# One PSUM bank moved from the first-pass scores to the second-pass scores of an attention kernel

**Profile.** One profiled execution on the slowest core, in us unless ns is written; L12 is line 12 of the kernel. 1 busy time (PEld: TensorE's weight loads), 2 busy tenths in 40 slices (PEclk: granted clock), 3 DMA queues, 4 the chain that ended last, 5 costly groups with the idle time before them and its releaser, 6 DMA issues.

```text
span 1315.2 us, 23724 instructions
## 1 busy us (share of the span) xinstructions
PE 1098.9 (84%) x8772; PEld 582.2 (44%) x8772; DVE 1031.7 (78%) x1892; ACT 934.6 (71%) x1970; POOL 597.2 (45%) x314
## 2 busy tenths in 40 slices
PE   6798999999889889789888989889889889862653
PEld 3354555555444445345444445445444334441221
DVE  7787987776689996867689997866689998715975
ACT  4486777877889986656979986756988886734422
POOL 5121046711369996101259997101269993002630
PEclk9898999999999999979999999979999999975996
DMA  4677665554546564335446654435347552011210
GB/s 130 98 141 151 102 104 86 100 100 93 92 83 132 129 120 88 56 63 113 74 81 132 124 116 100 72 59 108 66 81 121 88 96 43 1 58 21 72 36 8
DMA packets 67523, 116.36 MB, mean 88 GB/s; under 512 B 18128, under 2 KB 44624, under 8 KB 60848
## 3 DMA queue, kind: packets, MB, share of 16 engines
q1 hardware_dynamic: 67408, 114.85, 45.7%
HBM read 60.12 MB, written 1.18 MB: 47 GB/s over the span
## 4 chain that ended last, share of the span: by engine, by line
PE 54%; DVE 19%; ACT 11%; issue 7%; POOL 5%; DMA 3%; SPq 1%; DVEq 0%; POOLq 0%
PE ps_o L724 13%; PE ps_s L711 13%; PE ps_m L699 11%; DVE mx L1229 5%; ACT prob L922 3%; PE misc L746 3%; PE misc L760 3%; DVE hs L1434 2%; PE misc L774 2%; PE misc L807 2%; POOL xc L1189 2%; DVE wbuf L1434 2%; POOL hs L1182 1%; PE misc L829 1%; DMA bc<-bc_scratch 1%
## 5 line engine op out<-in xcount | busy, mean ns | idle before, releaser
L1229 DVE TENSOR_REDUCE mx<-ps_m 128x1 f32<-128x512 f32 x1024 | 655.6, 683 | 178.6 <-PE ps_m L699 176.2
L922 ACT ACTIVATE prob<-ps_s 128x512 f32<-128x512 f32 x1024 | 565.3, 600 | 227.1 <-PE ps_s L711 222.5
L711 PE MATMUL ps_s<-qp,kp 98*128 98x256 bf16 x2048 | 402.6, 279 | 33.0 <-ACT prob L922 32.4
L699 PE MATMUL ps_m<-kp,qp 96*128 96x512 bf16 x1024 | 388.5, 389 | 20.0 <-DVE mx L1229 12.8
L711 PEld LDWEIGHTS ps_s<-qp,kp 98*128 98x128 bf16 x2048 | 169.8, 99 | 293.4 <-ACT prob L922 175.6
L724 PE MATMUL ps_o<-prob,v_all 128*17 128x256 f32 x4096 | 280.6, 393 | 0.7 <-ACT prob L922 0.7
L1146 POOL TENSOR_TENSOR kpart<-krest,kpart 128x512 bf16<-128x512 f32 x55 | 64.2, 1166 | 188.9 <-ACT kpart L963 184.8
L1139 POOL TENSOR_TENSOR krest<-krest,kpart 128x512 f32<-128x512 f32 x28 | 32.4, 1156 | 247.6 <-ACT kpart L945 247.6
L724 PEld LDWEIGHTS ps_o<-prob,v_all 128*17 128x17 f32 x4096 | 95.6, 98 | 110.2 <-issue 58.7
L1104 POOL TENSOR_TENSOR xbuf<-u_s,bc 128x1024 f32<-128x1024 f32 x32 | 78.7, 2458 | 126.5 <-DVE u_s L1408 108.9
L699 PEld LDWEIGHTS ps_m<-kp,qp 96*128 96x128 bf16 x1024 | 101.7, 100 | 73.7 <-DVE mx L1229 37.5
(11 more groups left out here) (225 smaller groups left out, 1234.9 us busy)
## 6 DMA issues: line engine op xcount, KB each, us to landing
kp<-kpart SPq DMA_DIRECT2D x378, 128.0 KB, 3.3
ctx_c<-in_ctxT SPq DMA_DIRECT2D x109, 256.0 KB, 3.3
bc<-bc_scratch SPq DMA_DIRECT2D x128, 128.0 KB, 3.6
qp<-qpart SPq DMA_DIRECT2D x384, 8.0 KB, 3.2
wbuf<-in_winT SPq DMA_DIRECT2D x4, 1024.0 KB, 8.0
x_next<-in_x SPq DMA_DIRECT2D x8, 256.0 KB, 3.7
wbuf<-in_woutT SPq DMA_DIRECT2D x3, 512.0 KB, 6.2
wbuf<-in_wgT SPq DMA_DIRECT2D x2, 512.0 KB, 4.4
```

The lines of the kernel that those rows point to most:

```text
L699: mm(ps_m[:, U % 3, :], qp[0:SROWS, slot, t * P:(t + 1) * P], kp[0:SROWS, slot, c * 512:(c + 1) * 512], start=True, stop=True).then_inc(s_ ...
L711: last = mm(ps_s[:, i % 2, j * NQ:(j + 1) * NQ], kp[0:MROWS, slot, k * P:(k + 1) * P], qp[0:MROWS, slot, :], start=True, stop=True)
L922: f(prob[:, T % 3, half * 512:(half + 1) * 512], ps_s[:, i % 2, :], ACT.Exp).then_inc(s_exp, 1)
L1229: v.tensor_reduce(mx[:, head % 2, t, c:c + 1], ps_m[:, U % 3, :], AX_X, ALU.max).then_inc(s_red, 1)
```

**Timings so far.**

| what | value |
|---|---|
| time, median of 3 runs (lowest to highest) | 1317.72 us (1315.36 to 1317.85) |
| the profiled execution: time / span | 1316.96 us / 1315.2 us |
| PE matmul busy, share of the span | 1098.9 us, 84% |
| DVE busy | 1031.7 us, 78% |
| ACT busy | 934.6 us, 71% |
| POOL busy | 597.2 us, 45% |
| mean granted TensorE clock | 0.941 |
| first-pass maxima on DVE (L1229), 1024 times | 655.6 us, 683 ns each |
| exponentials on ACT (L922), 1024 times | 565.3 us, 600 ns each |

**Computes.**

```python
x = x + xattn(layernorm(x), ctx_512)      # 4 batches, 256 queries, 4096 keys, 16 heads of 16
x = x + mamba(layernorm(x))
x = x + ffn(layernorm(x))

def xattn(x, z):
    Q = (x @ Wq.T).reshape(B, xN, 16, 16)
    KV = (z @ Wkv.T).reshape(B, zN, 2, 16, 16)
    K, V = KV[:, :, 0], KV[:, :, 1]
    attn = softmax(einsum('bqhd,bkhd->bhqk', Q, K) * 0.25, axis=-1)
    return einsum('bhqk,bkhd->bqhd', attn, V).reshape(B, xN, 256) @ Wo.T
```

**Patch.** The second-pass scores `ps_s` get three banks where they had two, and the first-pass scores `ps_m` two where they had three. The waits follow: a first-pass unit U is now written once unit U-2 has been reduced (before: U-3), and a second-pass half i once the exponential of half i-3 is done (before: i-2). Two uses in the last mixer take the corresponding banks. No operation is added or removed.

```diff
--- before.py
+++ after.py
@@ -406,14 +406,14 @@
 
             return ctx_parts[c // 2][:, c % 2 * 512:(c % 2 + 1) * 512]
 
-        ps_s = es.enter_context(nc.psum_tensor("ps_s", [P, 2, 512], F32))
-        ps_m = es.enter_context(nc.psum_tensor("ps_m", [P, 3, 512], F32))
+        ps_s = es.enter_context(nc.psum_tensor("ps_s", [P, 3, 512], F32))
+        ps_m = es.enter_context(nc.psum_tensor("ps_m", [P, 2, 512], F32))
         ps_o = es.enter_context(nc.psum_tensor("ps_o", [P, 512], F32))
         misc = [es.enter_context(nc.psum_tensor(f"misc{k}", [P, 512], F32)) for k in range(2)]
         misc_b = [m[:, :].bitcast(BF16) for m in misc]
         decay = misc[1]
 
-        last_decays = ((ps_m[:, 0, :], ps_m[:, 1, :]), (ps_m[:, 2, :], ps_o[:, :]))
+        last_decays = ((ps_m[:, 0, :], ps_m[:, 1, :]), (ps_s[:, 2, :], ps_o[:, :]))
 
         bcd = nc.dram_tensor("bc_scratch", [2 * NS, NQ], F32, kind="Internal").ap()
 
@@ -693,10 +693,10 @@
                 if u == (PIECES[2][0] if head == 0 else 0):
                     pe.wait_ge(s_slot[slot], slot_loads(b, h))
 
-                if U >= 3:
-                    pe.wait_ge(s_red, U - 2)
+                if U >= 2:
+                    pe.wait_ge(s_red, U - 1)
                 t, c = tile_of(U)
-                mm(ps_m[:, U % 3, :], qp[0:SROWS, slot, t * P:(t + 1) * P], kp[0:SROWS, slot, c * 512:(c + 1) * 512],
+                mm(ps_m[:, U % 2, :], qp[0:SROWS, slot, t * P:(t + 1) * P], kp[0:SROWS, slot, c * 512:(c + 1) * 512],
                    start=True, stop=True).then_inc(s_m, 1)
 
             def pass2(b, h, s, half):
@@ -704,11 +704,11 @@
                 slot, i = h % RING, 2 * ((b * NH + h) * STEPS + s) + half
                 if s == 0 and half == 0:
                     free_wait(pe, *max_use(b * NH + h))
-                if i >= 2:
-                    pe.wait_ge(s_exp, i - 1)
+                if i >= 3:
+                    pe.wait_ge(s_exp, i - 2)
                 for j in range(2):
                     k = 4 * s + 2 * half + j
-                    last = mm(ps_s[:, i % 2, j * NQ:(j + 1) * NQ],
+                    last = mm(ps_s[:, i % 3, j * NQ:(j + 1) * NQ],
                               kp[0:MROWS, slot, k * P:(k + 1) * P], qp[0:MROWS, slot, :], start=True, stop=True)
                 last.then_inc(s_s, 1)
 
@@ -919,7 +919,7 @@
                 for half in range(2):
                     i = 2 * T + half
                     act.wait_ge(s_s, i + 1)
-                    f(prob[:, T % 3, half * 512:(half + 1) * 512], ps_s[:, i % 2, :], ACT.Exp).then_inc(s_exp, 1)
+                    f(prob[:, T % 3, half * 512:(half + 1) * 512], ps_s[:, i % 3, :], ACT.Exp).then_inc(s_exp, 1)
 
             def copy_sums(head):
 
@@ -1226,7 +1226,7 @@
                 head, u = U // UNITS, U % UNITS
                 dve.wait_ge(s_m, U + 1)
                 t, c = tile_of(U)
-                v.tensor_reduce(mx[:, head % 2, t, c:c + 1], ps_m[:, U % 3, :], AX_X, ALU.max).then_inc(s_red, 1)
+                v.tensor_reduce(mx[:, head % 2, t, c:c + 1], ps_m[:, U % 2, :], AX_X, ALU.max).then_inc(s_red, 1)
                 if u == UNITS - 1:
                     head_max(head)
 
@@ -1415,7 +1415,7 @@
                     v.tensor_tensor(flat(xc), flat(xc), flat(src), ALU.add).then_inc(s_conv, 1)
                 if kind == "gate_y" and b == AFTER:
                     dve.wait_ge(s_y, nth_mix(b, NS, NS))
-                    link(v.tensor_tensor(flat(y_s), flat(y_s), ps_s[:, :, :].rearrange("p a b -> p (a b)"), ALU.add))
+                    link(v.tensor_tensor(flat(y_s), flat(y_s), ps_s[:, 0:2, :].rearrange("p a b -> p (a b)"), ALU.add))
                     dve.wait_ge(s_silu, nth_mix(b, 2, 2))
                     v.tensor_tensor(flat(y_s), flat(y_s), flat(zs), ALU.mult).then_inc(s_yz, 1)
                 if kind == "start_y" and b == AFTER:
```

**Predicted.** TensorE was taken to set the pace in the attention steps. About 60 us of new waits, less 25 us given back, made the kernel about 35 us longer: 1352 us, range 1322 to 1382 us.

**Outcome.** Change in run time: +7.7%.

| kernel | median of the runs | ratio to the kernel before, 95% interval |
|---|---|---|
| before | 1317.78 us (1315.36 to 1324.64) | |
| changed | 1423.71 us (1417.52 to 1425.57) | 1.0774 [1.0736, 1.0812] |

The account below looks back on a forecast made before the run.

Parts of the forecast that it names:

- the quiet pair that the forecast was read from: Attention steps, quiet stretch: third unit waits for the first's maximum, about 0.4 us late; fourth for the second's, 0.5 us later.
- TensorE sets the pace: In the attention steps TensorE is the limiting engine, busy 84% of the span with few waits left at either bank group.
- about half lose 0.5 us, roughly 60 us in all: First-pass waits for maxima: about half of 256 pairs of steps lose 0.5 us, roughly 60 us beyond the present 12.8 us.
- some 0.4 us: Steps where VectorE has other jobs: a 1.22 us scan holds the first unit's maximum, costing some 0.4 us despite a projection.
- Less the 25 us that come back: Second-pass matmuls waiting for exponentials: a third bank removes most of their 32.4 us of waits, say 25 us.
- The way to the other side: New waits fall where TensorE would stand anyway, costing some 12 us against 25 us gained: 1305 us; chance of faster 0.09.

**Why the prediction was right in direction and wrong in size.**

The forecast was 1352 us (1322 to 1382), slower with a chance of 0.85; the kernel took 1423.71 us.

An odd step and the even one behind it make a pair; its four first-pass units are called C, D (odd step) and E, F (even step), in the order in which TensorE writes and VectorE reduces them. ScalarE's copy of a head's sums, once per head, cuts the kernel into 63 stretches of about one head each.

The main cause, with 68 of the 106 us: with two banks, unit F must wait until D's maximum is taken. In heads 5 to 8 of batches 1, 2 and 3 VectorE runs a scan of 1.2 us ahead of D's maximum, while the unit that it will need next, the next C, stands behind F on TensorE. This closes a ring of 4.64 us for each pair of steps, where 3.84 us had been enough, and twelve stretches grow from 183.9 to 242.4 us. With D's maximum put ahead of the scan, and two banks as before, they take 184.4 us and the kernel 1355.5 us. The other 35 to 38 us stay with two banks even so, and only a part of them was taken apart.

- What was right: that first-pass units would wait for maxima where they had not, holding up the second pass and the value product behind them on TensorE, and that the durations of maxima and exponentials would stay (683 and 600 ns, unchanged). With that one wait made stricter alone, the kernel before took 1419.47 us. For the quiet pair that the forecast was read from, the size was right too: E would come 0.4 us late and F 0.5 us later than it had run. The same pair in the changed kernel, from its timeline:

```profile
266.74 2.48 DVE L1229 TENSOR_REDUCE mx<-ps_m 128x1 f32<-128x512 f32 x4 [0.90 <-PE ps_m L699]
266.76 0.38 PE L699 MATMUL ps_m<-kp,qp 96*128 96x512 bf16 x1
...
267.49 0.39 PE L699 MATMUL ps_m<-kp,qp 96*128 96x512 bf16 x1 [0.35 <-DVE mx L1229]
...
268.08 0.39 PE L699 MATMUL ps_m<-kp,qp 96*128 96x512 bf16 x1
```

  D at 266.76 and E at 267.49 are 0.73 us apart, where they had run in 0.59 us together, or 0.21 us apart; F comes 0.59 us behind E, and stood 0.52 us behind it before.

- What was right by luck: the first 16 stretches, which have no mixer beside them, lost 16.6 us, or 0.26 us for each of their 64 pairs of steps, as much as half of them at 0.5 us, which was forecast. But the pairs did not lose it so. From start to start of C, the four pairs of a head lost 0.77, 0, 0.24 and 0 us in heads 7 to 11 of batch 0. The 0.77 us, which heads 4 to 11 all have (0.75 to 0.77), come where the forecast had no row: VectorE runs the subtraction for K between C's and D's maximum, and F waits for D's bank, as with the scan. One such pair in the changed kernel, E at 202.42 and F at 203.61:

```profile
201.67 0.69 DVE L1229 TENSOR_REDUCE mx<-ps_m 128x1 f32<-128x512 f32 x1 [0.90 <-PE ps_m L699]
...
202.28 0.68 DVE L1359 TENSOR_TENSOR krest<-misc,kpart 128x512 f32<-128x512 f32 x1
202.42 0.39 PE L699 MATMUL ps_m<-kp,qp 96*128 96x512 bf16 x1 [0.35 <-DVE mx L1229]
...
203.61 0.39 PE L699 MATMUL ps_m<-kp,qp 96*128 96x512 bf16 x1 [0.58 <-DVE mx L1229]
```

- The forecast began with "TensorE sets the pace" in the attention steps. In heads 5 to 8 of batches 1, 2 and 3, where the scans of a mixer stand in odd steps, it was not: in one of them VectorE was busy for 15.16 of 15.34 us, GpSimd for 15.15 and TensorE for 14.03. VectorE has no slack there to make up for time in which it runs dry.

- The step that failed most is "about half lose 0.5 us, roughly 60 us in all": one price for all pairs of steps, taken over to the stretches with scans. For them the scan was taken to stand ahead of C's maximum, and the cost called "some 0.4 us". That rested on a row of head 9 of batch 2 (a scan at 764.25, maxima from 765.39), and on a misreading of it. The units written, in order, show the first maximum behind that scan to be F's of the pair before; C's began at 765.97. So the scan stands there in an even step, between the maxima of E and F, and the wait until about 766 was one that the kernel before had already:

```profile
766.11 0.39 PE L699 MATMUL ps_m<-kp,qp 96*128 96x512 bf16 x1 [0.48 <-DVE mx L1229]
```

  In the twelve heads the scan stands between the maxima of C and D, so F waits for what is left of C's maximum, the scan and D's: 0.7 us, and 1.7 us where the subtraction for K stands there too. And that delay is not paid once and then absorbed: VectorE runs dry behind F, because the next unit stands behind F on TensorE, so two full engines turn by turn instead of side by side, with 4.64 us for each pair of steps where 3.84 had been enough. These twelve stretches, 184 us before, lost 58.5 us. Moving D's maximum ahead of the scan, with two banks as they are, brought the kernel to 1355.5 us and these stretches to 184.4 us; moving the scans to the even steps, where they fall between E and F, brought 1364.23 us and 190.3 us; and the first move with three banks did nothing (ratio 1.0018 [0.9987, 1.005]).

- "Less the 25 us that come back" failed as well: nothing that can be measured came back. The kernel before with the stricter wait and only two banks of second-pass scores took 1419.47 us, the changed one with three 1423.71 us, ratios 1.0767 [1.0718, 1.0817] and 1.0774 [1.0736, 1.0812]. The waits for exponentials did go, from 32.4 to 5.2 us, but half of that, to 16.0 us, went with the stricter wait alone: while TensorE waits for a maximum the exponentials get done. The third bank took the other 11 us away, and the waits for maxima were 16 us longer with it (132.0 against 116.3 us).

- The clock was left out of the sum. In six of the eight long stretches of batches 1 and 2 the granted clock fell to 0.50 behind a wait, and they took 20.6 to 20.7 us; the two at a clock of 1.00 took 19.1 us. That is about 9 us in these eight. The four of batch 3 had clocks of 0.84 to 0.96, as much as four or five such falls, an estimate of 7 us more; so of the 58.5 us some 42 are left for the ring at full clock. The falls came with the ring: in the kernel before, and with D's maximum ahead of the scan, all twelve stretches had a clock of 1.00. This is read from the traces; no run held the clock fixed.

- The way to the other side, that the new waits would cost only some 12 us, was far off: TensorE's waits for maxima grew by 119 us, from 12.8 to 132.0 us. By stretches, 55.4 of the 132.0 us fell in the twelve, 16.4 in the first 16.

- What stays open: of the 35 us that the two banks still cost once the scan is out of the ring (1355.5 against 1320.49 us in the same session), 15 us lie in the first 16 stretches, where the waits of E and F are as above. The 20 us of the 35 other stretches were not taken apart. TensorE's waits for maxima in that kernel are 76.7 us, 16.4 of them in the first 16 stretches, 9.4 in the twelve and 47.5 in the other 35, against 12.8 us in the whole kernel before; this says where, but not which order makes them. No run moved the subtraction for K.

**What to carry to other kernels.**

The number of buffers between two engines that each work in order is read from both orders: go to each wait "for the n-th last", find what stands ahead of that item on the engine that frees it, and what stands behind the waiting instruction on the other. If the engine that frees it gets its next work from behind the waiting instruction, the delays form a ring, whose round trip sets the pace even though neither engine is full; where both are nearly full, price that round trip, and not one delay. Count the items in the rows, to know which one a wait is for: a row from one place, read one item off, gave the price for all scans here. A long job between two short ones is cheap in one gap and dear in the other: here 68 us hung on the side of a maximum on which a scan of 1.2 us stood. Waits at two groups of buffers on the same engine are not added up: here taking one away gave nothing that could be measured while the other one stood.

**What the runs showed of the hardware.**

The granted clock fell from 2.4 to 1.2 GHz and stayed there for some 3.4 us (from about 453.6 to 457) in a head of the changed kernel. TensorE had been busy for 1.65 of the 2.00 us up to 451.57 and was then idle for 1.70 us. In the neighbouring head the same wait of 1.70 us, with the same work around it, left the clock at 1.00. At the low clock the value product took 1.91 us instead of 1.06.
